# An attention kernel: the bias-row copies are issued in four groups between other loads

## What was changed

The eight copies into `bias_table` are issued in four groups, 1, 1, 2 and 4 of them. The first two copies go out in `run(-1, 5)`. The third and fourth go out in `run(-1, 6)` behind the bias load of pair 0 and the `Wout` load `KC + 3`. The last four go out in `run(-1, 7)` behind the bias load of pair 1 and the `Wout` load `KC + 4`. Each group has a semaphore of its own, and SyncE waits for a group before the first bias load that reads it (pairs 0, 1, 2 and 4).

```diff
-        tab_out = [sem("tab_out0"), sem("tab_out1"), sem("tab_out_rest")]; rows_out = sem("rows_out")
+        tab_out = [sem("tab_out0"), sem("tab_out1"), sem("tab_out_mid"), sem("tab_out_rest")]; rows_out = sem("rows_out")
...
                 sp.wait_ge(rows_out, 16)
-                for h in range(0, H, 2):
-                    sp.dma_start(table[h:h + 2, :].rearrange("a (p u) -> p a u", p=P),
-                                 bass.AP(rows.tensor, h * RW, [[0, P], [RW, 2], [1, RW]])).then_inc(tab_out[min(h // 2, 2)], 16)
+
+            def copy_rows(pairs, done):
+
+                for p in pairs:
+                    sp.dma_start(table[2 * p:2 * p + 2, :].rearrange("a (p u) -> p a u", p=P),
+                                 bass.AP(rows.tensor, 2 * p * RW, [[0, P], [RW, 2], [1, RW]])).then_inc(done, 16)
...
                 if is_lead_in(b) and p == 5:
                     load_weights(KC + 2)
                     store_table()
-                if is_first(nb) and np_ < 3:
-                    sp.wait_ge(tab_out[np_], (16, 16, 16 * (PAIRS - 2))[np_])
+                    copy_rows([0], tab_out[0])
+                if is_first(nb) and np_ in (0, 1, 2, 4):
+                    done = {0: 0, 1: 1, 2: 2, 4: 3}[np_]
+                    sp.wait_ge(tab_out[done], (16, 16, 32, 64)[done])
                 if nb is not None:
                     load_bias(nb, np_)
                 if is_lead_in(b) and p in (6, 7):
                     load_weights(KC + p - 3)
+                if is_lead_in(b) and p == 5:
+                    copy_rows([1], tab_out[1])
+                if is_lead_in(b) and p == 6:
+                    copy_rows([2, 3], tab_out[2])
+                if is_lead_in(b) and p == 7:
+                    copy_rows([4, 5, 6, 7], tab_out[3])
```

## What the kernel has to compute

```python
h = silu(ln(pos @ w0 + b0, g0)); h = silu(ln(h @ w1 + b1, g1)); h = h @ w2 + b2
bias = h[i[:, None] - i[None, :] + n - 1]            # per head, shared by all batches
sim = einsum('bhid,bjd->bhij', l2norm(q) * q_scale, l2norm(k) * k_scale) * 8 + bias
out = einsum('bhij,bjd->bhid', softmax(masked(sim)), v)
return x + ln(out.reshape(b, n, H * DH) @ Wout, g_out)
```

## The kernel as it stood

| | |
|---|---|
| time, median of 3 runs | 1234.03 us (1230.12 to 1236.24) |
| the profiled execution | 1228.58 us, span 1226.8 us |
| granted TensorE clock, mean of the span | 0.946 |
| PE busy | 1022.7 us (83%) |
| DVE busy | 830.9 us (68%) |
| POOL busy | 648.2 us (53%) |
| ACT busy | 602.9 us (49%) |
| `bias_table` copies | 8 of 640 KB, median 11.4 us from issue to landing |
| `Wout` loads | 4 of 512 KB, median 8.2 us |
| `tb` bias loads | 64 of 512 KB, median 3.6 us |

### One profiled run, no edit

One profiled execution on the slowest core, in us unless ns is written; L12 is line 12 of the kernel. 1 busy time (PEld: TensorE's weight loads), 2 busy tenths in 40 slices (PEclk: granted clock), 3 DMA queues, 4 the chain that ended last, 5 costly groups with the idle time before them and its releaser, 6 DMA issues.

```text
span 1226.8 us, 22323 instructions
## 1 busy us (share of the span) xinstructions
PE 1022.7 (83%) x5984; PEld 705.7 (58%) x5984; DVE 830.9 (68%) x2182; ACT 602.9 (49%) x1657; POOL 648.2 (53%) x1255
## 2 busy tenths in 40 slices
PE   0655888799888889798888988898888978899888
PEld 0332456576565656575566756566565756567556
DVE  7544586866776576865877576865867566876763
ACT  4242565644555255543655255652656245553670
POOL 5222565745566365743756364743756355754760
PEclk9877799999899999999898989999899989999899
DMA  5108111112111211112111121122102111111111
GB/s 176 43 18 241 52 52 36 36 61 78 53 35 53 80 59 37 36 61 80 53 35 53 45 73 42 36 69 72 60 29 64 49 63 53 35 61 61 52 35 52
DMA packets 39007, 72.93 MB, mean 59 GB/s; under 512 B 4793, under 2 KB 5313, under 8 KB 38865
## 3 DMA queue, kind: packets, MB, share of 16 engines
q1 hardware_dynamic: 38864, 71.24, 18.0%
HBM read 62.80 MB, written 13.67 MB: 62 GB/s over the span
## 4 chain that ended last, share of the span: by engine, by line
PE 43%; issue 17%; DVE 17%; POOL 15%; ACT 5%; DMA 2%; DVEq 1%; ACTq 0%; POOLq 0%; SPq 0%
PE ps_g L659 12%; PE ps_g L550 10%; POOL pr L936 8%; PE ps_o L637 5%; PE ps_pt L622 4%; PE ps_s L612 3%; DVE pr L1181 3%; POOL rq L866 3%; PE ps_s L613 3%; DVE qss L1113 2%; ACT qsq L790 2%; ACT pr L823 2%; PE ps_qt L601 1%; DVE bn L1056 1%; DMA pts<-L_cond_Wout 1%
## 5 line engine op out<-in xcount | busy, mean ns | idle before, releaser
L823 ACT ACTIVATE pr<-pr,mn 128x512 f32<-128x512 f32 (+3 forms) x512 | 283.9, 555 | 290.4 <-DVE mn L1181 289.3
L936 POOL TENSOR_TENSOR pr<-pr,rr 128x128 f32<-128x128 f32 (+3 forms) x512 | 364.5, 743 | 0.0
L1181 DVE CUSTOM_DVE_ANT_0 pr<-ps_s,tb,nsn 128x512 f32<-128x512 f32 (+3 forms) x512 | 269.9, 546 | 132.2 <-PE ps_s L613 124.8
L612 PE MATMUL ps_s<-ka,qa 128*128 128x512 f16 (+3 forms) x512 | 163.0, 318 | 114.6 <-DVE mn L1181 88.7
L622 PE MATMUL ps_pt<-ident,pr 128*128 128x128 f32 x1280 | 206.0, 289 | 14.4 <-DVE pts L1226 10.0
L866 POOL TENSOR_TENSOR rq<-qssg,half 128x8 f32<-128x8 f32 x64 | 106.8, 1669 | 135.9 <-DVE qssg L1116 135.9
L622 PEld LDWEIGHTS ps_pt<-ident,pr 128*128 128x128 f32 x1280 | 157.9, 149 | 34.2 <-issue 19.5
L612 PEld LDWEIGHTS ps_s<-ka,qa 128*128 128x128 f16 x512 | 50.9, 99 | 206.5 <-DVE mn L1181 133.7
L637 PE MATMUL ps_o<-pts,v 128*64 128x512 f32 (+3 forms) x1024 | 164.3, 453 | 0.0
L613 PE MATMUL ps_s<-kb,qb 65*128 65x512 f16 (+3 forms) x512 | 162.3, 317 | 0.0
L846 ACT ACTIVATE pts<-ps_pt 128x512 f32<-128x512 f32 x192 | 112.0, 584 | 100.0 <-PE ps_o L637 97.0
(11 more groups left out here) (146 smaller groups left out, 1603.1 us busy)
## 6 DMA issues: line engine op xcount, KB each, us to landing
tb<-bias_table SPq DMA_DIRECT2D x64, 512.0 KB, 3.6
xs<-x SPq DMA_DIRECT2D x32, 256.0 KB, 4.3
res<-x SPq DMA_DIRECT2D x32, 256.0 KB, 3.2
out<-res SPq DMA_DIRECT2D x32, 256.0 KB, 2.0
bias_table<-bias_rows SPq DMA_DIRECT2D x8, 640.0 KB, 11.4
pts<-L_cond_Wq SPq DMA_DIRECT2D x4, 512.0 KB, 5.9
pts<-L_cond_Wout SPq DMA_DIRECT2D x4, 512.0 KB, 8.2
qn<-L_cond_w SPq DMA_DIRECT2D x1, 1024.0 KB, 11.6
```

The lines of the kernel that those rows point to most:

```text
L612: pe.matmul(o, qa[p % 2][:, h, rows], ka[:, 0:S_N[t]], start=True, stop=False)
L823: act.activation(e, e, ACT.Exp, bias=mn[:, s, t:t + 1], scale=-1.0, accum_out=rs[:, s, t:t + 1]).then_inc(exp_done, 1)
L936: m = pool.tensor_tensor(e, e, rr[:, s, t:t + 1].broadcast_to([P, S_N[t]]), ALU.mult)
L1181: dve.tensor_tensor_reduce(pr[:, s, S_AT[t]:S_AT[t] + S_N[t]], ps_s[i % 2][:, 0:S_N[t]], tb[p % 2][:, h, off:off + S_N[t]], 1.0, nsn[:, t, ...
```

## Forecast, written ahead of the run

The prediction took one DMA queue to bound the kernel where the change acts. From 1234.0 us it took 6.3 us for the closed gap (1227.7) and half a microsecond for the clock: 1227.2 us, range 1222.0 to 1233.0.

## On the chip

New time over old: 0.9939, so faster.

The changed kernel takes 1224.86 us (median of 20 runs, 1216.62 to 1232.62). The kernel before, run beside it on the same chips, takes 1232.47 us (median of 20 runs, 1223.97 to 1238.92). The ratio is 0.9939, with a 95% interval of 0.9916 to 0.9963: 7.6 us shorter, 4.6 to 10.4 us by the interval.

What follows compares the result with a forecast made beforehand.

Steps and rivals of the forecast that it cites:

- TensorE's gap of 6.26 us closes: Lead-in, TensorE idle until 119.63 us for the third `Wout` load: the load lands near 110 us, closing the whole 6.26 us.
- the queue has drained by about 104 us: SyncE's queue in the lead-in: two copies (1.31 MB, about 4 us) and the first bias load drain before 106.47 us.
- The fourth load, now behind two copies, comes well in time: Fourth `Wout` load, behind copies three and four: about 2.8 MB from 106.5 us put it at 116 us, needed about 128 us.
- The slower end that the prediction named: Mixed copies and loads drain worse, fourth `Wout` load lands after 134 us, TensorE waits; about 1241 us, slower 0.05.
- The saved time goes through to the end: Lead-in gets shorter by 6.3 us and everything behind it moves up: 1234.0 to 1227.7 us.
- A sooner return of the clock: Behind the lead-in gap: a slightly sooner return of the clock may add half a microsecond, giving 1227.2 us.
- The time of 1227.2 us: Whole kernel: predicted time, range 1222.0 to 1233.0 us; faster 0.54, same 0.41, slower 0.05.

## Review

### Why the prediction was right

The main cause of the measured 7.6 us (4.6 to 10.4) is that TensorE no longer waits for the third of the four `Wout` loads. Before, that load was queued behind eight copies of 640 KB and a bias load, took 13.1 us to land, and TensorE stood idle 6.26 us for it. After, it meets an empty queue, lands in 3.2 us, and TensorE's wait is 0. Two kernels that differ in this order alone show it, both with two copies early and six late. With the load in front of the six, the kernel took 1228.88 us, 0.9947 of before (0.9925 to 0.9969), and TensorE did not wait for it. With the load behind the six, it took 1235.87 us, 0.9997 of before (0.9974 to 1.002), and TensorE waited 8.78 us.

Point by point:

- *TensorE's gap of 6.26 us closes, and no more than that, because TensorE is then held by its own transposes.* Right. TensorE was held by its own transposes until 112.37 us, and the load had landed at 108.7 us. TensorE's product with the null value, which reads the load, started 6.3 us earlier, counted from the making of the bias rows ahead of it.
- *With only two copies ahead, the queue has drained by about 104 us, before the third load goes out.* Right. The bias load of pair 0 landed at 104.0 us, the DMA share from 104.2 to 105.4 us was 0.00, and the third load went out at 105.5 us. The margin was 1.5 us, and it hangs on more than the rate of 324 GB/s: SyncE waited 3.8 us for the first copy to land before it issued this bias load at 99.36 us, and the load took 4.6 us more.
- *The fourth load, now behind two copies, comes well in time.* Right in the outcome: forecast at 116 us, it landed at 117.5 us, ten microseconds before its use. The sum was short: counted from the issue of the third load it took 12.0 us, and not the 9.5 us of the forecast. The rate held (315 GB/s, beside 324 in the sum), but 3.8 MB moved in that time, and not the 2.8 MB counted up to this load. Behind six copies it came just in time: with all six late copies ahead of it, it landed at 126.6 us and TensorE's weight load waited 0.5 us. The slower end that the prediction named, a fourth load later than TensorE asks for it, did not come.
- *The saved time goes through to the end.* Right within the noise: the wait fell by 6.26 us and the time by 7.6 us (4.6 to 10.4). From the other side, with six more copies in front of the load in the kernel before, TensorE's wait grew by 15.4 us and the kernel by 16.6 us (10 to 23).
- *A sooner return of the clock adds half a microsecond.* Not seen; the term was reckoned from no row, and no run shows it. In the profiled executions the twelve products behind the gap ran in 4.98 us after and 3.79 us before, with the granted clock over them at 0.54 and 0.75; a little later the clock was the higher one after, 0.83 against 0.62. The lead over the kernel before was 7.3 us at the null-value product, 6.1 us behind these products and 7.0 us at 156.5 us, so the clock took and gave back about as much. Whether it explains the 0.8 us between 6.8 us forecast and 7.6 us measured stays open, and the interval is wider than that.
- *The time of 1227.2 us.* The measured 1224.86 us lie 2.3 us below it, and 1.6 us of these are the starting point: the kernel before had taken 1234.03 us when the forecast was made; it took 1232.47 us beside the change, and 1235.89 us beside the experiments. How near the absolute time came is in part luck; the difference and the ratio are what bears the prediction out.

On the order of one queue, the Trainium skill, page "DMA: Bandwidth & Descriptors", section "Queues, rings and completion order", says that each DMA engine consumes its descriptors in ring order. The traces are in line with it: the same 512 KB load landed in 13.1 us behind the copies and in 3.2 us without them.

### What to carry to other kernels

When an engine waits for a small load while the DMA engines are full, look at what was issued ahead of it on the queue, and ask of each of those transfers when its first reader needs it. Issue late what is read late, and put the load with the nearest reader in front; the total of bytes, and the full DMA engines, may stay as they are. The gain ends where the reader's next own dependence begins, here TensorE's transposes, so it can be read from the trace as the smaller of the wait and the time the load can move.

### What the runs showed of the hardware

- A long backlog reaches the issuing engine. One copy took 0.63 us to issue at first (5.62 us for eight in the kernel before); with fourteen copies in a row the last six took 14.18 us, and SyncE was held that long from issuing anything else.
- In stretches of 12 and 13 us with a DMA share of 0.94 to 1.03, the copies and the loads mixed with them moved at 246 to 332 GB/s. A landing time worked out from a rate and the bytes in front can miss by several microseconds even where the rate holds: with the third load put back behind the copies, it landed at 121.1 us instead of the 117.5 us expected, at 282 GB/s, as 6.1 MB moved until then and not 5.0 MB.
- The runs of one kernel scatter by more than this change is worth, and the granted clock goes with it: of 20 runs of the changed kernel the fastest took 1216.62 us at a mean granted clock of 0.952, the slowest 1232.62 us at 0.938.
